# More filler products around the first chain and the early sums, no zero-row product, a new issue order

**Profiler page.** The page is one execution under the profiler, slowest core; times in us unless marked ns, Lnnn a source line. Parts: engine busy times, 40 slices in busy tenths (PEclk is TensorE's granted clock), DMA queues, the critical chain, the costliest instruction groups (busy, mean ns, idle before and its releaser), DMA issues.

```text
span 617.1 us, 13011 instructions
## 1 busy us (share of the span) xinstructions
PE 595.6 (97%) x4502; PEld 550.9 (89%) x4502; DVE 496.4 (80%) x1077; ACT 396.9 (64%) x849; POOL 384.1 (62%) x360
## 2 busy tenths in 40 slices
PE   7779999799999999999999999999999999999997
PEld 6534886599999999999999999899999999999997
DVE  5796799788999899987999889898989895455444
ACT  5987777377677766867587767686676633616240
POOL 1494574579686997699678977697768773001000
PEclk9779999999999999999999999999999999999999
DMA  8763213101212204120404021210422000000000
GB/s 281 269 156 136 82 71 139 68 14 72 74 78 90 70 4 150 50 110 3 150 2 141 21 86 66 90 72 4 148 66 95 1 14 11 13 1 14 1 22 10
DMA packets 18466, 45.43 MB, mean 74 GB/s; under 512 B 2847, under 2 KB 13664, under 8 KB 14178
## 3 DMA queue, kind: packets, MB, share of 16 engines
q1 hardware_dynamic: 18402, 44.61, 21.0%
HBM read 40.15 MB, written 1.31 MB: 67 GB/s over the span
## 4 chain that ended last, share of the span: by engine, by line
PE 87%; POOL 3%; ACT 3%; issue 3%; DVE 2%; DMA 0%; SPq 0%; DVEq 0%; ACTq 0%; POOLq 0%
PE ps L1265 25%; PE ps L1069 14%; PE ps L1070 13%; PE ps L1071 13%; PE ps L1204 5%; PE ps L1314 2%; PE ps L1118 2%; POOL st L511 1%; POOL yacc L524 1%; PE ps L1084 1%; PE ps L1139 1%; PE ps L1064 1%; PE ps L1233 1%; PE ps L1326 1%; PE ps L1161 1%
## 5 line engine op out<-in xcount | busy, mean ns | idle before, releaser
L511 POOL TENSOR_TENSOR st<-st,rows_ring 128x512 f32<-128x512 f32 x128 | 164.0, 1285 | 85.6 <-DVE st L949 85.5
L1265 PE MATMUL ps<-down,inner_ring 128*128 128x128 f32 (+1 forms) x1408 | 171.5, 275 | 0.0
L1265 PEld LDWEIGHTS ps<-down,inner_ring 128*128 128x128 f32 (+1 forms) x1408 | 165.6, 191 | 2.6 <-issue 1.7
L750 ACT ACTIVATE sg<-ps 128x512 f32<-128x512 f32 x176 | 104.6, 596 | 82.5 <-PE ps L1071 72.5
L949 DVE TENSOR_TENSOR_SCAN st<-dA,ps 128x512 f32<-128x512 f32 x128 | 154.9, 1212 | 2.3 <-PE ps L1204 1.2
L1018 DVE TENSOR_TENSOR inner_ring<-sg,ps 128x512 f32<-128x512 f32 x176 | 119.1, 678 | 43.3 <-PE ps L1071 23.4
L524 POOL TENSOR_TENSOR yacc<-yacc,st 128x512 f32<-128x512 f32 x96 | 124.8, 1300 | 4.2
L698 ACT ACTIVATE dA<-delta,A 128x255 f32<-128x255 f32 x256 | 104.7, 495 | 0.2
L1069 PE MATMUL ps<-xhi,up_hi 128*128 128x256 f32 x352 | 103.9, 295 | 0.1
L1071 PE MATMUL ps<-xhi,up_lo 128*128 128x256 f32 x352 | 99.8, 283 | 0.0
L1070 PE MATMUL ps<-xlo,up_hi 128*128 128x256 f32 x352 | 99.7, 283 | 0.0
(11 more groups left out here) (150 smaller groups left out, 864.3 us busy)
## 6 DMA issues: line engine op xcount, KB each, us to landing
rows_ring<-bc SPq DMA_DIRECT2D x31, 1024.0 KB, 5.3
moved_rows<-inner_ring SPq DMA_DIRECT2D x96, 32.0 KB, 1.9
inner_ring<-gate_w SPq DMA_DIRECT2D x1, 1408.0 KB, 7.3
inner_ring<-up_w SPq DMA_DIRECT2D x1, 1408.0 KB, 10.0
down<-down_w SPq DMA_DIRECT2D x2, 512.0 KB, 10.4
out<-X SPq DMA_DIRECT2D x8, 128.0 KB, 1.9
rows_ring<-bc SPq DMA_DIRECT2D x1, 768.0 KB, 5.6
X<-x SPq DMA_DIRECT2D x1, 768.0 KB, 9.8
```

The source lines that it names most:

```text
L511: nc.gpsimd.tensor_tensor(st[:, i % NST], st[:, i % NST], row, ALU.mult).then_inc(s["m_p"], 1)
L750: nc.scalar.activation(sg[:, k % 2], two(bank_of(q, 2 * j)), ACT.Silu).then_inc(s["f_sg"], 1)
L1265: ins = nc.tensor.matmul(bank_of(q, 2 * NP + e)[:, c * H:(c + 1) * H], act_in, down[0:rows, e, n, :], start=n == 0, stop=n == NB - 1)
```

**Timings so far.**

| what | value |
|---|---|
| median of three runs | 618.04 us (617.25 to 619.1) |
| profiled execution, its time and its span | 618.93 us, 617.1 us |
| TensorE busy (matmul) | 595.6 us, 97% of the span |
| VectorE / ScalarE / GpSimd busy | 496.4 / 396.9 / 384.1 us |
| chain that ended last, TensorE's share | 87% |

**Task.**

```python
x = x + mamba(layernorm(x))    # conv of 4 taps, softplus, new = dA * state + d * B * h, y = sum_n(new * C) + D * h
x = x + moe(layernorm(x))      # out += w_e * ((x @ up[e]) * silu(x @ gate[e])) @ down[e], all 8 experts computed
x = x + attend(layernorm(x))   # relu(q k / 256) squared, times v, gated by u
x = x + moe(layernorm(x))
```

**Patch.** It sets the numbers of fillers in the first sequence's chain higher (`m_turn` 8 to 11, `m_ph` 2 to 5, `m_xp` 3 to 5), adds fillers ahead of `m_cv` and `m_dt` of the first sequence and of `m_turn`, `m_ph` and `m_cv` of the second, and puts three zero products ahead of each of the early sums of the first sequence. `fill` uses identity products before the sums begin and zero products while the bank is summed. The zero-row product that opened the first bank of each of the 16 feed-forwards is gone; the first real product opens it. Nearly all planning constants get new values.

```diff
+WARM = {"m_turn": 11, "m_ph": 5, "m_cv": 2, "m_xp": 5, "m_dt": 3, "turn1": 7, "ph1": 7, "cv1": 6, "early": 3, "sum":
+        2, "out": 6}
-WARM = {"m_turn": 8, "m_ph": 2, "m_xp": 3, "sum": 2, "out": 6}
...
+            summed = []
+            def fill(count):
+                if not summed:
+                    warm(rot[0], count)
+                elif summed[-1] < NS - 1:
+                    add_zeros(rot[0], count)
...
+                elif u == 1:
+                    fill(WARM["turn1"])
...
+                elif u == 1:
+                    fill(WARM["ph1"])
...
+                fill(WARM["cv1" if u else "m_cv"])
                 pe.wait_ge(s[f"w_diag{0 if u else 1}"], 1)
...
-                    warm(rot[0], WARM["m_xp"])
+                    fill(WARM["m_xp"])
...
+                    fill(WARM["m_dt"])
...
+                summed.append(n + u * NS)
                 if n > NS // 2:
                     add_zeros(rot[0], WARM["sum"])
+                elif n and u == 0:
+                    add_zeros(rot[0], WARM["early"])
...
-                nc.tensor.matmul(bank_of(q, 0), ones_rows[2 * LOW:2 * LOW + 1, :], rowb[2 * LOW:2 * LOW + 1, :], start=True, stop=False)
                 pe.wait_ge(s["n_hi"], norms["q", q] + 1)
                 for k in range(2):
-                    nc.tensor.matmul(first[:, k], gate_hi[:, cols[k]], xhi[q % 2][:], start=False, stop=False)
+                    nc.tensor.matmul(first[:, k], gate_hi[:, cols[k]], xhi[q % 2][:], start=k == 0, stop=False)
```

More of the change, by code:

```diff
@@ L62 @@
 """.split()
[L65 to L68, removed]
-PERIOD = 70.0
[L71 to L89, removed]
@@ L90 @@
-TAPS = {"split_in": 50.762, "lo_in": 60.743, "split_rows": 162.496, "lo_rows": 164.634, "h_table": 69.291}
-WARM = {"m_turn": 8, "m_ph": 2, "m_xp": 3, "sum": 2, "out": 6}
[L92 to L110, removed]
@@ L111 @@
-LEAD = {"dbx": -4.865, "scan": -2.315}
-STATE = {"dbx": -2.158, "scan": -0.34, "mulC": 1.077, "sum": 4.471}
+AT = {"second": 34.778, "norm": -4.831, "norm2": -0.234, "route": 3.214, "pair": 1.681, "down": 19.414, "expert":
+      1.556, "attend_norm": 1.051, "attend": 9.369, "attend_stretch": 1.484, "in": -145.308, "in_stretch": 1.7,
+      "soft": -119.069, "early": -85.672, "early_step": 0.905, "late": -50.959, "late_step": 1.0, "scan": -77.2,
+      "state": 4.201, "rows": 1.164, "dx": -7.358, "y0": -20.411, "m_out": -2.079, "m_gate": 3.198, "weights":
+      -111.151}
@@ new lines @@
+PERIOD = 70.0
+M_IN = {"m_stats": -3.514, "m_pow": -1.192, "m_nb": 0.004, "m_norm": 1.12, "m_turn": 1.767, "m_hi": 2.901, "m_lo":
+        4.327, "m_ph": 4.915, "m_pad": 5.206, "m_tap0": 7.251, "m_cv": 13.425, "m_mul1": 4.815, "m_add1": 8.096,
+        "m_mul2": 8.885, "m_add2": 9.575, "m_mul3": 9.905, "m_add3": 10.291, "m_h": 13.589, "m_xp": 14.107, "m_xe":
+        16.406, "bc_out": 20.426, "m_dt": 17.543, "m_bias": 7.174}
+M_SOFT = {"m_delta": 10.19}
+M_GATE = {"m_pg": -2.507, "m_g": -4.06}
@@ new lines @@
+M_OUT = {"m_gate": 2.46, "m_out": 4.468, "m_res": 6.581}
+NORM = {"n_stats": -0.469, "n_pow": -1.074, "n_nb": 2.123, "n_norm": 2.456, "n_turn": 4.285, "n_hi": 4.256, "n_lo":
+        5.084}
+ROUTE = {"r_logits": -1.215, "r_top": 0.318, "r_pick": 2.049, "r_th": 9.691, "r_weight": 9.704}
+ATTEND = {"a_pb": -0.995, "a_b": -0.187, "a_qk": 0.988, "a_pu": 0.82, "a_u": 2.229, "a_sc": 3.381, "a_rl": 3.966,
+          "a_sq": 5.675, "a_pv": 5.303, "a_v": 5.96, "a_av": 6.571, "a_ua": 9.384, "a_wo": 9.253, "a_x": 11.723,
+          "a_bias": 5.651}
@@ new lines @@
+PAIR = {"gate": 0.102, "up": 1.156, "silu": 1.229, "inner": 1.99}
+EXPERT = {"down": 1.281, "combine": 5.55}
+EARLY = {"f1": [-5.086, -0.811, -0.168, -0.017], "f2": [0.403, 0.906, 1.193, 1.228, 1.174, -0.122, 2.363, 5.218],
+         "scan": [7.018, -2.989, -1.803, -0.993], "state": [-0.062, 0.012, -0.007], "in": [-11.487, 5.158, -7.054,
+         -1.298], "soft": [-5.102, -19.235, 11.352, 2.293], "early": [13.051, 1.445, -10.735, -0.365], "late":
+         [-28.598, 4.374, 3.674, 2.538], "attend": [-0.44, -1.134, 0.175, -1.321, -0.671, -0.625, 4.536, 4.944]}
@@ new lines @@
+TAPS = {"split_in": 30.056, "lo_in": 61.179, "split_rows": 157.45, "lo_rows": 167.154, "h_table": 65.983}
+WARM = {"m_turn": 11, "m_ph": 5, "m_cv": 2, "m_xp": 5, "m_dt": 3, "turn1": 7, "ph1": 7, "cv1": 6, "early": 3, "sum":
+        2, "out": 6}
+WEIGHTS = {"split_gate0": 72.406, "split_gate1": 78.321, "lo_gate0": 68.719, "lo_gate1": 80.579, "split_up0": 87.468,
+           "split_up1": 99.416, "split_uv": 85.054, "load_x": 119.873, "load_down": 88.716, "lo_up0": 97.979,
+           "lo_up1": 101.209, "lo_uv": 190.292, "lo_up2": 116.204, "lo_up3": 126.135, "lo_rw": 104.97, "diag1":
+           59.349, "diag0": 64.979}
@@ new lines @@
+SHIFT = {"m_stats": [51.344, -9.932, 10.911], "m_pow": [68.478, 4.251, 3.808], "m_nb": [51.333, -5.35, 6.36],
+         "m_norm": [47.046, -8.696, 5.337], "m_turn": [27.751, -3.326, 6.508], "m_hi": [45.703, -10.366, 5.226],
+         "m_lo": [57.116, -12.58, 3.188], "m_ph": [46.679, -8.548, 2.976], "m_pad": [59.185, -10.622, 2.522],
[3 rows of a table added]
+         "m_xp": [57.465, 0.393, 7.452], "m_xe": [50.697, -10.059, 16.056], "bc_out": [1.808, -17.53, -2.516], "m_dt":
+         [51.987, 6.056, 8.416], "m_delta": [36.1, 14.703, -6.506], "m_gate": [-10.442, 4.111, 3.906], "m_out":
+         [-7.764, 1.344, 0.52], "m_res": [-9.615, 1.367, 1.562], "m_dx": [6.373, -3.479, -2.149], "m_y0": [20.942,
+         14.229, -15.133], "m_pg": [-23.518, 4.119, -31.294], "m_g": [46.734, 5.86, -0.816], "m_bias": [98.204,
+         -5.329, 20.122]}
@@ new lines @@
+PACE = {"first": [3.191, 4.924, 1.041, 0.97, -1.646, -1.877, -5.666, -5.89, -4.186, -7.866, -1.945, -5.004, -5.287,
+        -7.097, -10.893, -9.89], "second": [-2.565, -0.014, -0.996, -0.922, 1.985, 1.224, 1.5, 0.351, -1.914, -3.978,
+        -5.112, -7.543, -2.933, -4.419, -6.382, -2.67], "third": [2.608, 0.407, 5.235, 4.842, 3.389, 2.808, 1.119,
+        1.456, -0.981, 0.134, 0.291, 0.471, 1.145, 0.123, -0.578, -1.059], "later": [-0.547, 0.711, 3.105, 2.55,
+        1.517, -0.369, -0.763, -3.127, -1.64, -2.05, -3.336, -1.529, -2.211, -1.28, -1.948, -2.378]}
@@ L115, in start_of @@
+LEAD = {"dbx": -5.873, "scan": -2.036}
+STATE = {"dbx": -2.114, "scan": -0.497, "mulC": 1.339, "sum": 4.951}
 def start_of(s, which):
```

**Forecast.** Chains of short steps, partly at TensorE's lower clock, bind before about 64 us, a full TensorE after. Of 6.1 us slow products about 3 were kept, other terms adding nothing: 618.0 - 3 = 615 us, range 608.5 to 620.5.

**Effect.** Change in run time: -0.89%.

The changed kernel takes 612.24 us (median of four, 611.96 to 612.87) against 617.64 us of the kernel before beside it: 5.4 us less, ratio 0.9911 with a 95% interval of 0.9892 to 0.9929. The profiled executions have spans of 617.1 and 611.1 us.

A forecast was written before the change was run, and what follows sets the result against it.

The forecast's parts named there:

- TensorE is full behind 64 us, so the end moves with the first feed-forward's start and with the gaps after it: From about 64 us on: TensorE 97% full, so the first feed-forward's start and TensorE's later gaps set the end.
- 6.1 us of slow products, of which about 3 remain: Before 64 us: two convolutions and two late sums at the low clock; 6.1 us upper bound, about 3 us kept.
- Three zero products ahead of each early sum should mostly fit into the waits for GpSimd's states: First sequence's early sums: the added zero products mostly fit into waits for GpSimd; no size of their own.
- The other cost that I feared: Second sequence's chain: overfilled gaps delay it some 3 us, the clock rises no earlier, 621 us; chance of slower 0.16.
- The removed zero-row product gives nearly nothing: Ahead of each feed-forward: the first real product waited for ScalarE's copy all 16 times, 5.6 us; removal only lengthens that wait.
- I add nothing for the new order but width: Later gaps: the new order changes them in both directions; counted as nothing, only widening the range.

The follow-up runs named there:

- one half alone: The kernel before with the new planned times only from the fourth sequence, third feed-forward and later attentions on, old times for the front: 620.85 us, ratio 1.0061.

**Why the prediction was right in direction and wrong in size.**

I forecast a gain of 3 us, all of it from fillers ahead of the first feed-forward; the change brought 5.4 us. The main cause is the new issue order, not the fillers. With the new order, the old fillers and no zero-row products the kernel took 612.23 us, with the whole change 612.24; with the fillers alone in the old order it took 616.43 us, and its ratio of 0.9981 (0.9961 to 1.0001) does not exclude no gain. Below, the first gate product is the first real product of a feed-forward on TensorE.

- **"TensorE is full behind 64 us, so the end moves with the first feed-forward's start and with the gaps after it."** This held. With the fillers alone the first gate product came 1.9 us earlier, and from the third feed-forward on the distances stayed within 0.1 us of before, so nothing of the earlier start was given back there. Of the 6.0 us between the profiled spans of the whole change, 2.5 lie ahead of the first feed-forward's first gate product and 3.5 behind it.
- **"6.1 us of slow products, of which about 3 remain."** The mechanism was seen: the granted clock from 20 to 30 us rose from 0.66 to 1.00, and the first sum started at 26.67 us instead of 29.71. But with the fillers alone in the old order 1.9 us of it reached the first gate product (63.05 us instead of 64.94), not 3, and the new order reaches the same first gate product without them (62.38 us with the old fillers, 62.42 with the new). That the whole change gained 2.5 us there, near my 3, is luck: I had the wrong source for it. TensorE had no room for the three zero products ahead of each early sum: the sums came every 1.85 us, with 0.5 us of waits for GpSimd left, where the new order with the old fillers has 4.0 us. Without these zero products alone the first gate product came at 61.08 us.
- **"Three zero products ahead of each early sum should mostly fit into the waits for GpSimd's states."** Wrong. They filled the waits and then took more: 1.3 us of the early start. I set them against single waits and did not follow TensorE's backlog to the last sum, where VectorE already waited 5.0 us for it before. The other cost that I feared, that overfilled gaps delay the second sequence's chain by some 3 us, did not come: its convolution started at 21.83 us, with the old fillers in the new order at 22.38.
- **"The removed zero-row product gives nearly nothing."** Right. Put back, the time was 611.78 us. The first real product still waits for ScalarE's copy or for VectorE's use of the bank, 8.4 us in 15 of the 16 feed-forwards, and the stretch from the fourth to the eleventh feed-forward is even 0.4 us longer without it (234.00 against 233.60 us).
- **"I add nothing for the new order but width."** This is the step that failed: the order was set at nothing because I took its gaps to change in both directions, with no row to show that they cancel, and it is nearly the whole gain. Ahead of the first feed-forward the order alone brings 2.1 us: with the new planned times only for the front (scans of three sequences, two feed-forwards, weights), the first gate product came at 62.81 us instead of 64.94. Part of it lies among the states. GpSimd splits weights between them in both orders (1.7 us each); with the new order and the old fillers its first state starts at 22.68 us instead of 24.14, TensorE's longest wait among the sums is 1.2 instead of 1.7 us, and the granted clock from 40 to 50 us is 1.00 instead of 0.77. The other part is VectorE's (its lines stand below this list). VectorE's add of the first sequence's output into X stood behind a 0.70 us product and a 1.22 us scan of the second sequence before, and ends at 61.30 us, 2.8 us after the output product's start; after, it stands ahead of the product, and ends at 58.76 us, 1.6 us after that start. The third sequence's output product lost its wait of 1.25 us for GpSimd (the stretch around it shrank by 1.9 us). And with only the rest's order new (from the fourth sequence and the third feed-forward on), the fourth to the eleventh feed-forward took 233.6 us instead of 236.4; before, weight loads there waited 1.7 us ahead of transposes and 0.8 us for VectorE, and with the rest's order new these waits are gone. All these waits stand in the trace before; the last ones show in full only among the weight loads (2.5 us, against 1.1 us in the rows of the products).

VectorE before, around the add of the first sequence's output into X (L963):

```profile
58.98 0.70 DVE L935 TENSOR_TENSOR ps<-ps,rows_ring 128x512 f32<-128x512 f32 x1
59.77 1.22 DVE L949 TENSOR_TENSOR_SCAN st<-dA,ps 128x512 f32<-128x512 f32 x1
60.91 0.39 DVE L963 TENSOR_TENSOR X<-X,ps 128x256 f32<-128x256 f32 x1
```

And after, where the same add is L966:

```profile
58.34 0.42 DVE L966 TENSOR_TENSOR X<-X,ps 128x256 f32<-128x256 f32 x1 [0.19 <-PE ps L1179]
...
59.70 0.70 DVE L938 TENSOR_TENSOR ps<-ps,rows_ring 128x512 f32<-128x512 f32 x1
```

One thing works against the gain: the missing zero-row product costs about 0.06 us in each feed-forward. What remains open is which single constants close the waits of the steady part; only the two halves of the order were tried apart, and each half by itself has a wait that the whole does not have. Open too is what the two zero products ahead of each late sum are worth. Both kernels have them; after, they take 0.58 us each time from 43.90 us on, on a TensorE that does not wait until the sums end, and no run leaves them out.

The Trainium skill's page "TensorE: Matmul & The Clock Gate" (Part 1, the HAM clock gate) says that products issued while the array is cold run at 1.2 GHz and the later ones at 2.4 GHz. The trace agrees: a 128x256 product in split halves starts 0.21 us after the one before it in the slow stretch and 0.12 us in the fast one. The time won that way need not reach the end of the stage: with these slow products the first gate product of the new order came at 62.38 us, without them at 62.42.

**What to carry to other kernels.**

A filler is worth what the next join downstream gets of it: follow the faster clock to the product that ends the stage, and count the fillers themselves there, since a backlog turns them into work. Where an engine is full over most of the span, list its small waits, those of the weight loads too, and treat an issue-order change as a change of those waits; here that was nearly all of the 5.4 us. An issue order moved in part can be slower than the old one although the whole is faster, because the seam makes waits longer: here one half alone took 620.85 us against 617.04 us before, with one wait grown from 1.25 to 4.6 us.

**What the runs showed of the hardware.**

After two waits of TensorE of 1.7 and 1.6 us near 114 and 118 us, the granted clock fell in some executions and not in others. In the profiled execution of the changed kernel, 121 to 123 us:

```profile
121.00:123.00 2.00, 2.00 (x12) 2.00 (x11) 1.60 (x4) 0.25 (x1) 1.90 (x3) 0.50 0.00 0
```

The columns are the stretch, the sum, busy time of the five engine rows, and then granted clock, DMA share and GB/s; the clock is 0.50, the level of 1.2 GHz. In the execution without the early zero products, with the same two waits 1.3 us earlier, it stayed at 1.00 from 112 to 129 us; the same window:

```profile
121.00:123.00 2.00, 2.00 (x19) 2.00 (x19) 1.43 (x6) 1.41 (x6) 1.38 (x2) 1.00 0.12 32
```

The stretch from the second to the third feed-forward took 37.76 us in the first and 36.32 us in the second, so this accident moves the time by about 1.4 us. The same page of the Trainium skill says that the count of slow products varies between runs of one kernel. Here it varied between kernels whose code in this stretch is the same; and of the four executions of the kernel without the early zero products, one had a mean granted clock of 1.000 and a span of 608.3 us, the others 0.992 to 0.994 and 609.3 to 609.8 us (where their clock fell, no trace shows). A single profiled span should therefore be compared by stretch.
